# State-space stage: decays held in PSUM, a scan in two chained halves, and B rows spread by DMA from a DRAM scratch

## The diff under test

The decays of a step go to a PSUM tile `decays` of one step instead of to four SBUF slots, in two halves of 512 tokens; each half may be written once the scan of the step before has read that half. The scan becomes two scans of 512 tokens, the second of which starts from the last state of the first. The rows of B are no longer spread by TensorE and copied by ScalarE: ScalarE writes them once per batch as f32 (`b32`), one DMA writes them 16 times each to a DRAM scratch (1 MB), and one DMA per step reads a row back to all 128 partitions of `bn` (512 KB), four slots deep.

```diff
@@ -68,6 +68,7 @@
 
 BLOCKS, RANK, LINEARS = 3, 32, 6
 K3 = 3 * 2 * N
+COPIES = 16
 
 
 def keep_on_chip(nc, ctx):
@@ -104,6 +105,12 @@
     return mm
 
 
+def write_rows(sp, pr, b_rows, b):
+
+    sp.wait_ge(pr.b_rows, b + 1)
+    sp.dma_start(b_rows[b % 2], pr.b32[:].unsqueeze(1).broadcast_to([N, COPIES, T])).then_inc(pr.b_written, 16)
+
+
 def turn_tokens(pe, out, x, ident):
 
     for c in range(CH):
@@ -127,6 +134,9 @@
         self.x2T, self.mag, self.soft = sb("x2T", [P, T]), sb("mag", [P, T]), sb("soft", [P, T])
         self.dt, self.u, self.z = sb("dt", [P, 2, T]), sb("u", [P, 2, T]), sb("z", [P, 2, T])
         self.bc = sb("bc", [K3, 2, T], BF16)
+        self.b32 = sb("b32", [N, T])
+        self.b_rows = sem("b_rows")
+        self.b_written = sem("b_written")
 
         self.x2T_ready = sem("x2T_ready")
         self.x2T_copied = sem("x2T_copied")
@@ -206,7 +216,7 @@
 
             act.wait_ge(self.dt_raw, b + 1)
             act.activation(self.mag[:], side[:], ACT.Abs, bias=keep["b_dt"][:]).then_inc(self.mag_done, 1)
-            wait(act, self.a_ready, N * (b - 1))
+            wait(act, self.a_ready, 2 * N * (b - 1))
             settle(act, settled)
             act.activation(self.slot(self.dt, b), side[:], ACT.Relu, bias=keep["b_dt"][:]).then_inc(self.mag_done, 1)
         elif n == 7:
@@ -214,6 +224,8 @@
             act.activation(self.soft[:], self.mag[:], ACT.Exp, scale=-1.0).then_inc(self.soft_exp, 1)
         if n == 8:
             act.wait_ge(self.bc_raw, 3 * b + 1)
+            wait(act, self.b_written, 16 * b)
+            act.activation(self.b32[:], side[0:N, :], ACT.Identity, bias=keep["b_bc"][0:N]).then_inc(self.b_rows, 1)
             settle(act, settled)
             act.activation(self.slot(self.bc, b), side[0:K3, :], ACT.Identity,
                            bias=keep["b_bc"][:]).then_inc(self.bc_part, 1)
@@ -465,6 +477,7 @@
                 wait(sp, xT_ready, 2 * i)
                 wait(sp, xx_made, i)
                 sp.dma_start(xin[:], x_dram[:, bass.ds(i, 1)].rearrange("p b c d -> p (b c) d")).then_inc(x_in, 16)
+            write_rows(sp, pr, d["b_rows"], 0)
 
         @block.gpsimd
         def _(pool):
@@ -946,18 +959,17 @@
         x2T_ready, dt_ready, bc_part, u_ready, z_ready = pr.x2T_ready, pr.dt_ready, pr.bc_part, pr.u_ready, pr.z_ready
         a_ready, xb_ready, yz_ready = pr.a_ready, pr.xb_ready, pr.yz_ready
         x2 = sb("x2", [P, CH, P])
-        a, bn, xb = sb("a", [P, DEEP, T]), sb("bn", [P, DEEP, T]), sb("xb", [P, DEEP, T])
+        bn, xb = sb("bn", [P, DEEP, T]), sb("xb", [P, DEEP, T])
         h, hc = sb("h", [P, 4, T]), sb("hc", [P, 2, T])
         l_stats, l_mv = sb("l_stats", [P, CH, 6]), sb("l_mv", [P, CH, 2])
         l_var_eps, l_rstd = sb("l_var_eps", [P, CH]), sb("l_rstd", [P, CH])
-        b_bank, c_bank = ps("b_bank", T), ps("c_bank", T)
+        decays, c_bank = ps("decays", T), ps("c_bank", T)
 
         pool_settled, dve_settled, act_settled = sem("s_pool_settled"), sem("s_dve_settled"), sem("s_act_settled")
         pool_const = sem("pool_const")
 
         x2_in = sem("x2_in")
-        b_ready = sem("b_ready")
-        b_copied = sem("b_copied")
+        bn_in = [sem(f"bn_in{k}") for k in range(DEEP)]
         scanned = sem("scanned")
         c_ready = sem("c_ready")
         hc_ready = sem("hc_ready")
@@ -971,11 +983,24 @@
 
         @block.sync
         def _(sp):
+            def read_row(b, n):
+                wait(sp, xb_ready, step_count(b, n) - DEEP + 1)
+                sp.dma_start(bn[:, n % DEEP, :], d["b_rows"][b % 2, n].unsqueeze(1).broadcast_to(
+                    [COPIES, P // COPIES, T])).then_inc(bn_in[n % DEEP], 16)
+
             sp.dma_start(x2[:], rows_of(x_all, 1)).then_inc(x2_in, 16)
-            sp.wait_ge(l_x2_ready, CH)
-            with sp.Fori(2, BATCH) as i:
-                wait(sp, x2T_ready, i)
-                sp.dma_start(x2[:], rows_of(x_all, i)).then_inc(x2_in, 16)
+            sp.wait_ge(pr.b_written, 16)
+            for b in range(BATCH):
+                for n in range(N):
+                    read_row(b, n)
+                    if n == 12 and b + 2 < BATCH:
+                        sp.wait_ge(x2T_ready, b + 2)
+                        if b + 2 == BATCH - 1:
+                            sp.wait_ge(l_x2_ready, CH)
+                        sp.dma_start(x2[:], rows_of(x_all, b + 2)).then_inc(x2_in, 16)
+                if b + 1 < BATCH:
+                    write_rows(sp, pr, d["b_rows"], b + 1)
+                    sp.wait_ge(pr.b_written, 16 * (b + 2))
 
         @block.gpsimd
         def _(pool):
@@ -984,8 +1009,8 @@
                 b = at(i, n)[0]
                 if at(i, n)[1] == 0:
                     pool.wait_ge(u_ready, b + 1)
-                pool.wait_ge(b_copied, g + 1)
-                wait(pool, scanned, g - DEEP + 1)
+                pool.wait_ge(bn_in[n % DEEP], 16 * (N // DEEP * b + at(i, n)[1] // DEEP + 1))
+                wait(pool, scanned, 2 * (g - DEEP + 1))
                 settle(pool, pool_settled)
                 pool.tensor_tensor(xb[:, n % DEEP, :], slot(u, b), bn[:, n % DEEP, :], ALU.mult).then_inc(xb_ready, 1)
 
@@ -1017,18 +1042,10 @@
 
         @block.tensor
         def _(pe):
-            def spread_b(i, n):
-                b, k = at(i, n)
-                g = step_count(b, k)
-                if k == 0:
-                    pe.wait_ge(bc_part, 3 * b + 3)
-                wait(pe, b_copied, g)
-                for f in range(2):
-                    mm = pe.matmul(b_bank[:, half(f)], pick[:, k, :], slot(bc, b)[:, half(f)], start=True, stop=True)
-                mm.then_inc(b_ready, 1)
-
             def spread_c(i, n):
                 wait(pe, hc_ready, step_count(i, n))
+                if n == 0:
+                    pe.wait_ge(bc_part, 3 * i + 3)
                 for f in range(2):
                     mm = pe.matmul(c_bank[:, half(f)], pick[:, N + n, :], slot(bc, i)[:, half(f)], start=True, stop=True)
                 mm.then_inc(c_ready, 1)
@@ -1049,8 +1066,6 @@
                     spread_c(i, n)
                     if n == 0 and done:
                         sum_states(i, -1)
-                    if more or n + LEAD < N:
-                        spread_b(i, n + LEAD)
                     if n:
                         sum_states(i, n - 1)
                     if done:
@@ -1063,8 +1078,6 @@
                             wait(pe, z_ready, i + 1)
                         pr.on_tensor(pe, side, x2[:], i + 1, n)
 
-            for n in range(LEAD):
-                spread_b(0, n)
             iteration(0, False, True)
             iteration(1, True, True)
             with pe.Fori(2, BATCH - 1) as i:
@@ -1074,37 +1087,28 @@
 
         @block.scalar
         def _(act):
-            def copy_b(i, n):
-                g = step_count(*at(i, n))
-                act.wait_ge(b_ready, g + 1)
-                wait(act, xb_ready, g - DEEP + 1)
-                act.activation(bn[:, n % DEEP, :], b_bank[:], ACT.Copy).then_inc(b_copied, 1)
-
             def decay(i, n):
                 b, k = at(i, n)
                 g = step_count(b, k)
                 if k == 0:
                     act.wait_ge(dt_ready, b + 1)
-                wait(act, scanned, g - DEEP + 1)
-                settle(act, act_settled)
-                act.activation(a[:, n % DEEP, :], slot(dt, b), ACT.Exp, scale=a_neg[:, k:k + 1]).then_inc(a_ready, 1)
+                for f in range(2):
+                    wait(act, scanned, 2 * g - 1 + f)
+                    settle(act, act_settled)
+                    act.activation(decays[:, half(f)], slot(dt, b)[:, half(f)], ACT.Exp,
+                                   scale=a_neg[:, k:k + 1]).then_inc(a_ready, 1)
 
             def iteration(i, done, more):
                 for n in range(N):
-                    if more or n + LEAD < N:
-                        copy_b(i, n + LEAD)
-                    if more or n + LEAD - 1 < N:
-                        decay(i, n + LEAD - 1)
+                    if more or n + 1 < N:
+                        decay(i, n + 1)
                     if more:
                         pr.on_scalar(act, act_settled, side, i + 1, n)
                     if done:
                         out.on_scalar(act, i - 1, n)
 
             act.preload_act_table_set("natural_log_exp_and_others")
-            for n in range(LEAD):
-                copy_b(0, n)
-                if n < LEAD - 1:
-                    decay(0, n)
+            decay(0, 0)
             iteration(0, False, True)
             iteration(1, True, True)
             with act.Fori(2, BATCH - 1) as i:
@@ -1116,15 +1120,19 @@
             def scan_state(i, n):
                 b, k = at(i, n)
                 g = step_count(b, k)
-                dve.wait_ge(a_ready, g + 1)
                 dve.wait_ge(xb_ready, g + 1)
                 wait(dve, hc_ready, g - 3)
-                dve.tensor_tensor_scan(h[:, n % 4, :], a[:, n % DEEP, :], xb[:, n % DEEP, :], 0.0, ALU.mult,
```

(11 more changed lines are left out.)

## The program it belongs to

```python
z = sigmoid(x @ Wz + bz)                       # B=8, L=1024, D=128
x_ssm = x @ Wx + bx
Bm, C = x @ WB + bB, x @ WC + bC               # N=16 columns each
dt = softplus(x @ Wdt + bdt)
A_bar = exp(dt[..., None] * -exp(A_log))       # (B, L, D, N)
x_db = x_ssm[..., None] * (dt[..., None] * Bm[..., None, :])
def ssm_step(h, inp):                          # scanned over L
    a_t, x_t, c_t = inp
    h_new = a_t * h + x_t
    return h_new, einsum('bdn,bn->bd', h_new, c_t)
_, y_ssm = scan(ssm_step, zeros((B, D, N)), (A_bar, x_db, C))
return (y_ssm * z) @ Wout + bout
```

## The kernel as it stood

| | |
|---|---|
| time, median of 3 runs (range) | 1146.46 us (1144.7 to 1149.79) |
| span of the profiled execution, core 0 | 1143.0 us |
| mean granted TensorE clock | 0.898 of full speed |
| busy, share of the span: PE, DVE, ACT, POOL | 75%, 87%, 51%, 62% |
| DVE busy between 520 and 620 us | 98.65 of 100 us |
| DMA: bytes moved, mean rate over the span | 17.48 MB, 15 GB/s |

### One profiled run, no edit

The page is one execution under the profiler, slowest core; times in us unless marked ns, Lnnn a source line. Parts: engine busy times, 40 slices in busy tenths (PEclk is TensorE's granted clock), DMA queues, the critical chain, the costliest instruction groups (busy, mean ns, idle before and its releaser), DMA issues. The chain is left out here.

```text
span 1143.0 us, 16978 instructions
## 1 busy us (share of the span) xinstructions
PE 855.1 (75%) x5132; PEld 625.4 (55%) x5132; DVE 994.4 (87%) x1846; ACT 586.6 (51%) x806; POOL 712.5 (62%) x538
## 2 busy tenths in 40 slices
PE   7899999998656666575586666674756657999995
PEld 5787877777323443343353444442534436878774
DVE  3567777767679999999999999999999996888887
ACT  3444444444556447456555565573565433555553
POOL 0334344434289788588667777586895872657656
PEclk9999999999759789799888888898897868999998
DMA  3000000000000000000000000000000001020101
GB/s 100 19 20 1 18 18 18 18 0 0 1 18 1 1 19 19 1 19 0 1 18 0 0 18 0 0 18 0 0 0 0 1 0 37 2 66 19 64 27 47
DMA packets 22755, 17.48 MB, mean 15 GB/s; under 512 B 2166, under 2 KB 19961, under 8 KB 22716
## 3 DMA queue, kind: packets, MB, share of 16 engines
q1 hardware_dynamic: 22716, 17.00, 4.7%
HBM read 5.99 MB, written 4.19 MB: 9 GB/s over the span
## 5 line engine op out<-in xcount | busy, mean ns | idle before, releaser
L990 POOL TENSOR_TENSOR xb_sb<-u_sb,bn_sb 128x1024 f32<-128x1024 f32 x128 | 452.9, 3562 | 135.0 <-ACT bn_sb L1081 89.6
L1122 DVE TENSOR_TENSOR_SCAN h_sb<-a_sb,xb_sb 128x1024 f32<-128x1024 f32 x128 | 368.2, 2877 | 5.3 <-POOL xb_sb L990 5.3
L1081 ACT ACTIVATE bn_sb<-b_bank 128x1024 f32<-128x1024 f32 x128 | 131.1, 1024 | 240.0 <-PE b_bank L1027 239.5
L1033 PE MATMUL c_bank<-bc_sb,pick_sb 96*128 (+1 forms) x256 | 94.5, 457 | 201.2 <-DVE hc_sb L1130 200.7
L1043 PEld LDWEIGHTS y<-ident_sb,hc_sb 128*128 128x128 f32 x1024 | 150.8, 168 | 36.1 <-issue 19.9
L1043 PE MATMUL y<-ident_sb,hc_sb 128*128 128x128 f32 x1024 | 165.7, 316 | 0.6 <-DVE yz_sb L314 0.6
L1033 PEld LDWEIGHTS c_bank<-bc_sb,pick_sb 96*128 96x128 bf16 x256 | 17.7, 104 | 264.5 <-DVE hc_sb L1130 258.7
L1130 DVE TENSOR_TENSOR hc_sb<-h_sb,c_bank 128x1024 f32<-128x1024 f32 x128 | 152.4, 1191 | 2.8 <-PE c_bank L1033 2.8
L1090 ACT ACTIVATE a_sb<-dt_sb,a_neg_sb 128x1024 f32 (+1 forms) x128 | 145.8, 1140 | 0.0
L1027 PE MATMUL b_bank<-bc_sb,pick_sb 96*128 (+1 forms) x256 | 92.5, 449 | 7.2 <-ACT bn_sb L1081 5.4
L717 ACT ACTIVATE probs_sb<-score,negmax_sb 128x128 f32<-128x128 f32 (+3 forms) x64 | 47.4, 740 | 78.4 <-DVE negmax_sb L748 78.3
(11 more groups left out here) (208 smaller groups left out, 1761.5 us busy)
## 6 DMA issues: line engine op xcount, KB each, us to landing
xin_sb<-L_attn_x SPq DMA_DIRECT2D x8, 512.0 KB, 3.7
out<-out_sb SPq DMA_DIRECT2D x16, 256.0 KB, 2.3
x_sb<-x_all_sb SPq DMA_DIRECT2D x7, 512.0 KB, 2.9
h_in_sb<-x_all_sb SPq DMA_DIRECT2D x12, 256.0 KB, 2.5
q_sb<-q SPq DMA_DIRECT2D x1, 384.0 KB
scale_sb<-scale SPq DMA_DIRECT2D x1, 384.0 KB
lora_a_sb<-lora_a SPq DMA_DIRECT2D x1, 96.0 KB
lora_b_sb<-lora_b SPq DMA_DIRECT2D x1, 96.0 KB
```

What stands on the lines that cost most here:

```text
L990: pool.tensor_tensor(xb[:, n % DEEP, :], slot(u, b), bn[:, n % DEEP, :], ALU.mult).then_inc(xb_ready, 1)
L1033: mm = pe.matmul(c_bank[:, half(f)], pick[:, N + n, :], slot(bc, i)[:, half(f)], start=True, stop=True)
L1081: act.activation(bn[:, n % DEEP, :], b_bank[:], ACT.Copy).then_inc(b_copied, 1)
L1122: dve.tensor_tensor_scan(h[:, n % 4, :], a[:, n % DEEP, :], xb[:, n % DEEP, :], 0.0, ALU.mult, ALU.add).then_inc(scanned, 1)
```

## On the chip

Run time went up by 1.1%.

The changed kernel takes 1159.31 us (median of 4 runs, 1157.32 to 1160.11) against 1146.22 us before: a ratio of 1.0108, with a 95% interval of 1.0090 to 1.0126. The range of the prediction holds the time, but its direction was wrong. The profiled execution spans 1157.2 us, 14.2 us more than before, while VectorE works 71.8 us less (922.6 us against 994.4). So VectorE, which had been busy all through the stage, now waits.

The account below looks back on a forecast made before the run. The prediction took VectorE to bound the stage, with its scan as what can shorten the path. It summed -71 (scan) - 10 (residual scaling, GpSimd) + 25 (chained halves) + 35 (late decays) = -21 us, so 1125 us, range 1075 to 1170.

Parts of the forecast that it names:

- What bounds the stage: VectorE bounds the stage; removing B's copy on ScalarE and its spreading on TensorE buys little by itself.
- A scan that reads its decays from PSUM does not take turns with GpSimd: VectorE's scan: two SBUF operands make it take turns with GpSimd; one in PSUM ends this.
- The gain from this: VectorE's scan no longer slowed by GpSimd: 118 x (2.88 - 2.28) = 71 us gained.
- The gain on VectorE's other pieces: Residual scaling and GpSimd should gain some 10 us more.
- The price of two chained halves: Scan split into two chained halves: an estimated 0.2 us more per step, some 25 us.
- The late decays: Exponentials stand behind ScalarE's projection pieces: about 10 us per batch, at most 65 us over seven batches; 35 counted.
- the sigmoid with its table loads, B with dt: ScalarE piece that the decays stand behind; it should cost 2 to 3 us.
- the transposed x: ScalarE's copy of it follows the residual; the next scan would begin about 3.3 us after that residual.
- The transfers were to keep ahead with four slots: Transfers of B, 512 KB per step of some 4 us, have four slots and should keep ahead.
- the way to the other side: All 65 us of waits behind ScalarE's pieces stand, second scan's start costs 0.35 us: 1175 us; slower by over 0.5%: 0.26.

## Review

### Why the prediction of 1125 us was wrong

The main cause: the decays lost their lead of three steps, and VectorE, which bounds the stage, waited 69.1 us for them. When the scans were given decays that were ready from the start, with all exponentials still made, the kernel took 1090.12 us instead of 1159.31. When only the order on ScalarE was changed, so that its pieces of other work came one step later, the wait fell to 3.6 us and the time to 1097.75 us.

- What bounds the stage: right. The prediction said that VectorE set the pace before, so that taking the copy of B from ScalarE and its spreading from TensorE would give little by itself. With the transfers of B alone, VectorE was busy for 98.8 to 99.4% of every window between 420 and 820 us and the kernel took 1161.65 us.
- A scan that reads its decays from PSUM does not take turns with GpSimd: right, as far as the runs show. The half scans keep to 1.19 to 1.23 and to 1.28 us each whatever GpSimd does, where the whole scan from SBUF took 2.27 to 4.46 us. No run has halves with the decays in SBUF, so the runs do not separate the place of the decays from the split; but before the change VectorE's product with C, which has one operand in PSUM, already kept to 1.19 to 1.22 us in all 128 steps. The Trainium skill, SBUF — State Buffer, section "SBUF: two separate sides", says that a VectorE operation with two SBUF inputs and a GpSimd operation that reads SBUF exclude each other for a whole instruction; the 3.65 us of a scan issued 0.85 us after GpSimd's product of 2.36 us, with the decays in SBUF, agrees with that (the product had 1.5 us left to run, and the scan took 1.4 us more than 2.28).
- The gain from this: the prediction counted 71 us for 118 of the 128 scans; for all, 128 x (2.877 - 2.28) = 76 us. The gain on VectorE's other pieces was put at 10 us and was 24: the scaling of the residual fell from 59.7 to 38.0 us, that in the layer norm of the last batch's input from 10.1 to 5.3, and the sum for dt rose by 2.7 us.
- The price of two chained halves: the prediction put 0.2 us per step, 25 us in all, without a row to work it out from. It was 2.52 - 2.20 = 0.32 us (the time from a scan's start to that of the product behind it, after and before), 41 us in all: a second instruction, and 0.1 us of waiting between the two halves. The scan as a whole so gained 368.2 - 155.5 - 164.2 - 13.3 = 35 us.
- The late decays: this step failed. The prediction had the mechanism, exponentials that stand behind ScalarE's other pieces, and with about 10 us per batch, 65 us in seven batches, nearly the size (69.1 us in all, 9.4 us in the batch that was read). But it then entered 35 us in its sum, because part would hide behind VectorE's own pieces, and named no piece that would do so. Only the sigmoid with its table loads was hidden: VectorE was scaling the residual for 4.52 us then. The three others met nothing to hide behind. The residual is itself the first link of the chain to the transposed x (3.80 us), and no piece of VectorE lies beside B with dt (3.68 us, of which 1.0 us is the new writing of B as f32) or the transposed product with z (1.92 us).
- TensorE's clock was not thought of. With the matmuls for B gone, its mean grant fell from 0.86 to 0.78 between 520 and 620 us, and the pieces that ScalarE waits for took longer; with the transfers of B alone, where VectorE has no wait for decays, it was 0.78 there too. With the rows of C spread twice, to give TensorE back its number of matmuls, the grant was 0.89, the wait 47.4 us and the time 1138.08 us. So some 22 of the 69 us came in this way.
- The transfers were to keep ahead with four slots: right within the stage. At its start they cost: GpSimd waits 5.9 us for the first row of B from DRAM and so the first scan 8.7 us for GpSimd instead of 5.3, and in the phase before, VectorE's first sum for dt waits for ScalarE 8.3 us instead of 5.8.

Sum by the two traces: -35 us for the scan, -24 for the other pieces of VectorE, +69 for the decays, +6 at the start and -2 for the rows of C, together +14 us, which is the 14.2 us between the spans. The forecast of -21 us is thus off by 35 us: +34 for the decays and +16 for the halves, less 19 that the scan and VectorE's other pieces gained beyond the forecast, and +4 for the start and the rows of C. That the range of 1075 to 1170 us holds the time is owed in part to gains that were counted too low. What happened is the way to the other side that the prediction named itself, with all 65 us standing and 0.35 us for the second start: it gave 1175 us, as it kept the gain on VectorE's other pieces at 10 us, and slower had a chance of 0.26.

### What to carry to other kernels

Before a buffer that runs ahead of the bottleneck is cut to one slot, list what else the engine that fills it does in order, and what each of those pieces waits for: a wait that had cost nothing behind a lead of three steps lands on the bottleneck whole. Count such a wait in full unless the trace shows a piece of the bottleneck's own work just where it falls. Where a lead can't be had, moving the other pieces behind the next fill can be worth nearly as much: here 61.6 us for a shift by one step, against 69.2 us with decays that were never late.

### What the runs showed that was not expected

- Making GpSimd's input come earlier made the scan slower: with B by transfers and the decays in SBUF, the mean scan rose from 2.877 to 2.990 us. In the steps that were read GpSimd had fallen into step with the scan, and 35 of the 128 scans took 3.6 to 3.9 us, none of them before. This reading of the trace says that when two engines take turns, the phase between them counts as well as the amount of work; no run tests it apart.
- Matmuls whose result is written over by the same values made the kernel faster by 21.2 us, as TensorE's granted clock rose from 0.78 to 0.89 in one window and the work that other engines wait for was done sooner.
- The write of the 16 rows to DRAM, 1 MB from 16 partitions, took 12.1 us to land, against 4.5 us for the 512 KB of one step that go to 128 partitions; it happens once per batch, and no wait of VectorE within the stage followed from it.
